# A quantised feed-forward layer: who writes the second bias, and how the outputs and rounding passes are shared between VectorE and ScalarE

## The chip, the core and the metric

One core of a Trainium2 chip. Its engines run at the same time and wait for each other by semaphores: TensorE (PE, matrix products into the eight accumulator banks), VectorE (DVE), ScalarE (ACT), GpSimd (POOL) and SyncE (SP, which issues the transfers here). The metric is the device time of one execution in microseconds, the median over runs; less is better.

## What is computed

The program is two layers on 2048 tokens of width 256: a gated network with a mixture of experts, then an adapter with a layer norm and a quantised feed-forward network. The change touches only the last part, which the reference gives as:

```python
def _quant_per_tensor(x):
    scale = jnp.maximum(jnp.max(jnp.abs(x)), MIN_RANGE) / QP      # QP = 127
    return (_ste_round(x / scale), scale)

def _qlinear(x2d, w, b):
    xq, sx = _quant_per_tensor(x2d)
    wq, sw = _quant_per_tensor(w)
    out = jnp.matmul(xq, wq.T) + b[None, :]
    return out * (sw * sx)

h = _qlinear(x.reshape(-1, D), w1, b1)        # 256 -> 1024
h = jax.nn.gelu(h, approximate=False)
o = _qlinear(h, w2, b2)                       # 1024 -> 256, bias added before the scale
# the result is x (the residual) + o
```

The scale of `h` needs the largest magnitude of all 2048 x 1024 values, so the second product cannot begin before the first one and its GELU are complete.

## The kernel before

The last stage is spread over `ffn1_sp`, `ffn1_pool`, `ffn1_act`, `ffn1_dve` and `ffn1_pe`. Every engine follows its own list of instructions in program order. `h_all` holds the hidden values, feature on the partition, as 8 chunks `f` of 128 features by 2048 tokens.

First product and GELU. PE fills four banks of one half of PSUM (`halves[f % 2]`) for each `f` (L1784), ACT reads them with GELU into `h_all` (L1691), and DVE takes the largest magnitude of each piece (L1737), then of all (L1740). PE then spreads this one number over the partitions (`max_everywhere`, L1770, into the last bank `halves[1][:, 3, :]`, called `pR`), and DVE reads it and works out the step and its inverse (`step_here`, L1707 to L1709). This is `hmax`; the same was done for the input as `xmax` (L1715).

Bias as products. The second product accumulates on banks that already hold the bias `b2`. `bias_parts` on POOL splits `b2` into three bfloat16 parts (L1668, L1670), and `add_bias` on PE puts them in each of the eight banks by three products with one row (L1790, 24 in all). Six of the banks are done ahead of the `hmax` product, the last two behind it. Between them stand `keep_warm` products (L212), whose result nobody reads.

Second product, in 16 units `u` = (chunk `f`, half of the tokens `c`), first all `f` for `c` = 0. For each unit DVE scales and rounds 1024 columns by adding a large number (`grid_h`, L1747), then either DVE (`back_h`, L1752; units `ON_DVE`) or ACT (L1697; units `ON_ACT`) subtracts it again into bfloat16 `hq`, and PE adds eight products of 256 columns, two for each of four batches `b` (L1818). After unit 7 the batches 0 to 3 are complete, after unit 15 the batches 4 to 7.

Outputs. A batch of `BY_POOL` is scaled out of its bank by ACT (L1703, at the place in ACT's list that `SCALED_AT` gives) and its residual is added by POOL (L1678). A batch of `BY_DVE` is done by DVE in one pass (L1764), behind all of its rounding work. SP stores the batches in `STORE_ORDER` (L1660).

The lines that set this order:

```python
ON_DVE = [1, 4, 9, 12, 15]
BY_POOL = [0, 1, 2, 3, 5]
SCALED_AT = {10: (0, 1), 11: (2,), 13: (3,), 14: (5,)}
BY_DVE = [4, 6, 7]
STORE_ORDER = [0, 1, 2, 3, 4, 6, 5, 7]
```

Of the kernel before, what the change touches and what calls it, by code (L numbers as in the profile page):

```python
# [16 lines left out]
P = 128  # L17
# [38 lines left out]
def build(nc, x, xT, itokA, itokC, Wi0, Wi1, Wo, sWi0, sWi1, sWo, g0, g1T, gamma0, beta0, routerT, guT, dnT,  # L56
# [35 lines left out]
    with ExitStack() as ctx:  # L92
# [1474 lines left out]
        def adapt_pe(pe):  # L1567
# [62 lines left out]
        b2_link, b2_done = sem("b2_link"), sem("b2_done")  # L1630

        b2_parts = [bet[0:1, n * D // 2:(n + 1) * D // 2].bitcast(BF16) for n in range(2)] + [
            row[0:1, 0:D // 2].bitcast(BF16)]
        b2_left = row[0:1, D:2 * D]
# [6 lines left out]
        ON_DVE = [1, 4, 9, 12, 15]  # L1641
        ON_ACT = [u for u in range(2 * FC) if u not in ON_DVE]
        BY_POOL = [0, 1, 2, 3, 5]
        SCALED_AT = {10: (0, 1), 11: (2,), 13: (3,), 14: (5,)}
        BY_DVE = [4, 6, 7]
# [16 lines left out]

        def bias_parts(pool):
            lk = linker(pool, b2_link)
            pool.wait_ge(ffn1_in, FFN1_LOADS)
            left = b2_sb[0:1, :]
            for n in range(3):
                lk(nc.gpsimd.tensor_copy(b2_parts[n], left))  # L1668
                if n < 2:
                    lk(nc.gpsimd.tensor_tensor(b2_left, left, b2_parts[n], ALU.subtract))  # L1670
                    left = b2_left
            nc.gpsimd.memset(b2_left[:, 0:1], 0.0).then_inc(b2_done, 1)
# [7 lines left out]
        def ffn1_act(act):  # L1680
            nc.scalar.activation(tiny[:, 52:53], iota_p[:, :], ACT.Gelu)
            act.wait_ge(r1_done, 1)
            nc.scalar.activation(x3q[:, :, 0:CH], x3T[:, :, 0:CH], ACT.Copy, bias=-MAGIC).then_inc(q1_act, 1)
            act.wait_ge(s1_done, 1)
            for n, (f, a, b) in enumerate(GELU):
                if n == 1:
                    act.wait_ge(r1_done, 3)
                    nc.scalar.activation(x3q[:, :, 2 * CH:3 * CH], x3T[:, :, 2 * CH:3 * CH], ACT.Copy,
                                         bias=-MAGIC).then_inc(q1_act, 1)
                act.wait_ge(mm1_done, MM1.index((f, (b - 1) // 2)) + 1)  # L1690
                nc.scalar.activation(h_all[:, f, a * CH:b * CH],  # L1691
                                     halves[f % 2][:, a:b, :].rearrange("p b n -> p (b n)"),
                                     ACT.Gelu, bias=b1s[:, f:f + 1], scale=s1).then_inc(g_done, b - a)
            for u in ON_ACT:
                f, c = UNITS[u]
                act.wait_ge(rh_done, u + 1)
                nc.scalar.activation(hq[:, f, c * HT:(c + 1) * HT], h_all[:, f, c * HT:(c + 1) * HT], ACT.Copy,  # L1697
                                     bias=-MAGIC).then_inc(qh_act, 1)
                for b in SCALED_AT.get(u, ()):
                    act.wait_ge(s2_done, 1)  # L1700
                    act.wait_ge(acc_done, b + 1)
                    bank = halves[b // 4][:, b % 4, :].rearrange("p (t d) -> p t d", t=TB)
                    nc.scalar.activation(X3[:, b * TB:(b + 1) * TB, :], bank, ACT.Copy, scale=s2).then_inc(sc_done, 1)  # L1703
# [7 lines left out]
        def ffn1_dve(dve):  # L1711
# [37 lines left out]
            def back_h(u):  # L1749
# [3 lines left out]
                                ALU.subtract).then_inc(qh_dve, 1)  # L1753
            for u in range(2 * FC):
# [5 lines left out]
            dve.wait_ge(s2_done, 1)  # L1760
            for b in BY_DVE:
                dve.wait_ge(acc_done, b + 1)
                bank = halves[b // 4][:, b % 4, :].rearrange("p (t d) -> p t d", t=TB)
                v.scalar_tensor_tensor(X3[:, b * TB:(b + 1) * TB, :], bank, s2, X[:, b * TB:(b + 1) * TB, :],  # L1764
                                       ALU.mult, ALU.add).then_inc(o_done, 1)
# [6 lines left out]
        def ffn1_pe(pe):  # L1772
# [15 lines left out]
            def add_bias(bank):  # L1788
                for n in range(3):
                    nc.tensor.matmul(bank.rearrange("p (t d) -> p t d", t=2), ones_h[0:1, :],  # L1790
                                     b2_parts[n].unsqueeze(1).to_broadcast([1, 2, D]), start=(n == 0), stop=False,
                                     skip_group_check=True)
            pe.wait_ge(b2_done, 1)
            pe.wait_ge(g_done, gelu_ready(FC - 2, 4))
            for n in range(3):
                add_bias(halves[0][:, n, :])
            keep_warm(pe, pL[1], 6)
            pe.wait_ge(g_done, gelu_ready(FC - 1, 2))
            for n in range(2):
                add_bias(halves[1][:, n, :])  # L1800
            pe.wait_ge(g_done, gelu_ready(FC - 1, 3))
            add_bias(halves[1][:, 2, :])
            keep_warm(pe, pL[1], 4)
            pe.wait_ge(g_done, gelu_ready(FC - 1, 4))
            max_everywhere(pe, hmax, pR, ht_rdy, hd_dn)
            add_bias(halves[0][:, 3, :])
            pe.wait_ge(rh_done, 1)
            add_bias(halves[1][:, 3, :])
# [12 lines left out]
            for u, (f, c) in enumerate(UNITS):  # L1821
                ready(u)
# [6 lines left out]
        with nc.Block() as blk:  # L1829
# [7 lines left out]
            def _(pool):  # L1837
                moe_pool(pool)
                adapt_pool(pool)
                bias_parts(pool)  # L1840
# [55 lines left out]
```

## Time and profile before

| what | us |
|---|---|
| runs | 596.22 (median), 596.17, 599.38 |
| the profiled execution, its own time | 598.88 |
| span of its trace, first to last instruction | 597.1 |
| PE busy in the span | 549.8 |
| DVE busy | 425.2 |
| ACT busy | 304.4 |
| POOL busy | 225.9 |

The stage that the change touches takes the last tenth of the span: its first GELU starts at 539.03, the last one ends at 557.77, the last unit of the second product starts on PE at 585.06, and the last store is issued at 588.2. Times in the trace are counted from the start of the span. Instructions on PE overlap: the start of the next one, not the length of one, tells its rate. The clock granted to PE is given as a share: 1.00 is 2.4 GHz, 0.50 is 1.2 GHz.

### The profile page before, as it was taken

What the parts mean: (1) busy time and instruction counts of PE and PEld (TensorE: products, weight loads), DVE (VectorE), ACT (ScalarE), POOL (GpSimd) and SP (SyncE); (2) the same over time, 40 slices, a digit from 0 to 9 for tenths busy, and PEclk for the clock granted to TensorE, in tenths of its full rate; (3) what the DMA queues carried; (4) which work ended last, traced back from release to release, by engine and by line L of the source; (5) the groups of instructions that cost most, each with busy time, mean ns of one, the idle gap of its engine ahead of it and who ended that gap; (6) DMA issues with size and microseconds to landing.
All of it is one profiled execution on the core that took longest, in us unless ns stands there. A gap on an engine that the chain in (4) does not pass through costs nothing.

```text
span 597.1 us, 12477 instructions
## 1 busy us (share of the span) xinstructions
PE 549.8 (92%) x4082; PEld 408.5 (68%) x4083; DVE 425.2 (71%) x831; ACT 304.4 (51%) x470; POOL 225.9 (38%) x279
## 2 busy tenths in 40 slices
PE   7899999999998999989699779998999998988991
PEld 4788888888897888868366546665666664643371
DVE  2979988887989889998378545544446662988693
ACT  4857664656555564645444323443333333678380
POOL 2000131505035550555536484744445541830022
PEclk9999999999999999989799988999999999999687
DMA  7995246273544526443310171226332214400003
GB/s 251 315 327 204 76 149 218 78 227 139 168 164 159 184 80 220 142 143 90 89 36 20 46 247 38 56 65 203 80 89 62 63 45 159 141 0 1 1 22 120
DMA packets 58659, 73.36 MB, mean 123 GB/s; under 512 B 15796, under 2 KB 48948, under 8 KB 58612
## 3 DMA queue, kind: packets, MB, share of 16 engines
q1 hardware_dynamic: 53844, 62.42, 32.6%
q0 software_dynamic: 4768, 10.30, 5.6%
q8 instruction: 31, 0.51, 0.3%
q14 instruction: 16, 0.13, 0.1%
HBM read 60.94 MB, written 11.76 MB: 122 GB/s over the span
## 4 chain that ended last, share of the span: by engine, by line
PE 54%; DVE 16%; issue 11%; POOL 9%; ACT 6%; DMA 2%; SPq 0%; POOLq 0%; ACTq 0%; DVEq 0%
PE psum_half L1375 5%; PE psum_half L1376 5%; PE psum_half L1377 5%; PE psum_half L916 4%; PE psum_half L918 4%; PE psum_half L917 4%; DVE ffn_area L820 3%; PE psum_half L1398 3%; PE psum_half L1400 3%; PE psum_half L1399 3%; PE psum_half L1385 2%; DVE moe_area L820 2%; DVE hid_hl L810 2%; DVE hid L802 2%; PE psum_half L939 2%
## 5 line engine op out<-in xcount | busy, mean ns | idle before, releaser
L916 PE MATMUL psum_half<-xt_area,ffn_area 128*128 128x256 f16 x512 | 139.5, 273 | 1.9 <-DVE ffn_area L787 1.4
L918 PE MATMUL psum_half<-xt_area,ffn_area 128*128 128x256 f16 x512 | 139.6, 273 | 0.0
L917 PE MATMUL psum_half<-xt_area,ffn_area 128*128 128x256 f16 x512 | 139.5, 273 | 0.0
L939 PE MATMUL psum_half<-ffn_area,hid_hl 128*128 128x256 f16 x256 | 70.3, 275 | 5.7 <-ACT E_out L565 5.6
L602 ACT ACTIVATE gelu_g<-psum_half 128x512 f32<-128x512 f32 x64 | 37.9, 592 | 73.4 <-PE psum_half L918 73.3
L942 PE MATMUL psum_half<-ffn_area,hid_hl 128*128 128x256 f16 x256 | 70.4, 275 | 0.0
L941 PE MATMUL psum_half<-ffn_area,hid_hl 128*128 128x256 f16 x256 | 70.4, 275 | 0.0
L1375 PE MATMUL psum_half<-moe_area,ffn_area 128*128 x156 | 60.7, 389 | 6.0 <-DVE ffn_area L1238 4.9
L820 DVE SCALAR_TENSOR_TENSOR ffn_area<-stage,ffn_area 128x1024 f16<-128x1024 f32 x46 | 60.8, 1338 | 3.0 <-ACT ffn_area L615 2.3
L1376 PE MATMUL psum_half<-moe_area,ffn_area 128*128 x156 | 60.7, 389 | 0.0
L1377 PE MATMUL psum_half<-moe_area,ffn_area 128*128 x156 | 60.5, 388 | 0.0
L1253 DVE SCALAR_TENSOR_TENSOR hid<-psum_half,book,gelu_g 128x512 f32<-128x512 f32 x39 | 29.3, 750 | 42.5 <-PE psum_half L1377 42.5
L802 DVE SCALAR_TENSOR_TENSOR hid<-psum_half,gelu_g 128x512 f32<-128x512 f32 x64 | 44.1, 689 | 20.5 <-ACT gelu_g L602 18.4
L916 PEld LDWEIGHTS psum_half<-xt_area,ffn_area 128*128 128x128 f16 x512 | 50.6, 99 | 8.3 <-DVE ffn_area L787 1.7
L917 PEld LDWEIGHTS psum_half<-xt_area,ffn_area 128*128 128x128 f16 x512 | 50.1, 98 | 6.5
L619 ACT ACTIVATE hid_hl<-hid 128x512 f16<-128x512 f32 x64 | 39.9, 624 | 27.9 <-DVE hid L802 27.0
L918 PEld LDWEIGHTS psum_half<-xt_area,ffn_area 128*128 128x128 f16 x512 | 50.1, 98 | 5.8
L459 POOL TENSOR_TENSOR tiny<-tiny 128x2 f32<-128x2 f32 x8 | 5.7, 714 | 124.3 <-DVE tiny L652 124.3
L810 DVE TENSOR_TENSOR hid_hl<-hid,hid_hl 128x512 f16<-128x512 f32 x64 | 43.8, 685 | 7.4 <-ACT hid_hl L619 7.4
L1398 PE MATMUL psum_half<-moe_area,hid_hl 128*128 x156 | 43.7, 280 | 4.8 <-DVE hid_hl L1262 4.7
L615 ACT ACTIVATE ffn_area<-stage 128x1024 f16<-128x1024 f32 x46 | 47.3, 1048 | 0.0
L1400 PE MATMUL psum_half<-moe_area,hid_hl 128*128 x156 | 43.7, 280 | 0.0
(257 smaller groups left out, 1157.7 us busy)
## 6 DMA issues: line engine op xcount, KB each, us to landing
stage<-in_Wi SPq DMA_DIRECT2D x16, 1024.0 KB, 4.9
stage<-in_guT SPq DMA_DIRECT2D x8, 1024.0 KB, 5.8
stage<-in_Wo SPq DMA_DIRECT2D x7, 1024.0 KB, 6.4
ffn_area<-moe_rows SPq DMA_DIRECT2D x16, 256.0 KB, 4.5
xt_area<-in_dnT SPq DMA_DIRECT2D x6, 512.0 KB, 7.2
xb_sb<-in_x SPq DMA_DIRECT2D x8, 256.0 KB, 2.8
residual_rows<-xb_sb SPq DMA_DIRECT2D x8, 256.0 KB, 7.2
xn_rows<-XN SPq DMA_DIRECT2D x8, 256.0 KB, 7.5
```

The source lines that it names most:

```text
L820: nc.vector.scalar_tensor_tensor(flat3(lo), src, scale, flat3(hi), ALU.mult, ALU.subtract).then_inc(conv_lo, 1)
L916: nc.tensor.matmul(o, wh[:, k, f], XTh[:, k, tok], start=(k == 0), stop=False)
L917: nc.tensor.matmul(o, wh[:, k, f], XTl[:, k, tok], start=False, stop=False)
L918: last = nc.tensor.matmul(o, wl[:, k, f], XTh[:, k, tok], start=False, stop=(k == KD - 1))
L939: nc.tensor.matmul(pD[:, t, 0:D], hh, woh[:, f, :], start=(p % PAIRS == 0 and c == 0), stop=False)
L941: nc.tensor.matmul(pD[:, t, 0:D], hh, wol[:, f, :], start=False, stop=False)
L942: last = nc.tensor.matmul(pD[:, t, 0:D], hl, woh[:, f, :], start=False, stop=(p % PAIRS == PAIRS - 1 and c == 1))
L1375: nc.tensor.matmul(bank[:, :], xgT[:, 0, k, :], wh, start=(k == 0), stop=False)
L1376: nc.tensor.matmul(bank[:, :], xgT[:, 1, k, :], wh, start=False, stop=False)
L1377: last = nc.tensor.matmul(bank[:, :], xgT[:, 0, k, :], wl, start=False, stop=(k == KD - 1))
L1398: nc.tensor.matmul(o, hT[:, 0, k, :], wh, start=(k == 0), stop=False)
L1400: last = nc.tensor.matmul(o, hT[:, 0, k, :], wl, start=False, stop=(k == KE - 1))
```

## The change

- `bias_parts` on POOL and the 24 one-row products of `add_bias` on PE are gone. ACT writes `b2` (already in SBUF on every partition, `b2_sb`) into the banks with one Copy of 128x512 each: seven banks right behind its last GELU, the eighth (`last_bank`, where `hmax` was spread) ahead of the rounding pass of unit 5, when PE has signalled `bank_free`.
- PE now waits for the last GELU, runs ten `keep_warm` products, the `hmax` product, waits for the first `grid_h`, runs four more and one product whose start leaves the last bank ready to be added to, and then waits for the bias (`bias_in`) at the first unit of each half.
- DVE keeps two rounding passes (units 1 and 6) in place of five (1, 4, 9, 12, 15); ACT has fourteen in place of eleven.
- DVE now makes the outputs of batches 0 to 3 as well, one behind each of the `grid_h` of units 11 to 14. ACT and POOL keep batch 5 only, ACT's part behind unit 15.

```diff
-        ON_DVE = [1, 4, 9, 12, 15]
+        ON_DVE = [1, 6]
-        BY_POOL = [0, 1, 2, 3, 5]
-        SCALED_AT = {10: (0, 1), 11: (2,), 13: (3,), 14: (5,)}
-        BY_DVE = [4, 6, 7]
+        BY_POOL = [5]
+        SCALED_AT = {2 * FC - 1: (5,)}
+        OUT_AT = {11: 0, 12: 1, 13: 2, 14: 3}
+        BY_DVE = [0, 1, 2, 3, 4, 6, 7]
...
-        def bias_parts(pool):
-            lk = linker(pool, b2_link)
-            pool.wait_ge(ffn1_in, FFN1_LOADS)
-            left = b2_sb[0:1, :]
-            for n in range(3):
-                lk(nc.gpsimd.tensor_copy(b2_parts[n], left))
-                if n < 2:
-                    lk(nc.gpsimd.tensor_tensor(b2_left, left, b2_parts[n], ALU.subtract))
-                    left = b2_left
-            nc.gpsimd.memset(b2_left[:, 0:1], 0.0).then_inc(b2_done, 1)
...
+            def write_bias(bank):
+                nc.scalar.activation(bank.rearrange("p (t d) -> p t d", t=TB), b2_sb.unsqueeze(1).to_broadcast([P, TB, D]),
+                                     ACT.Copy).then_inc(bias_in, 1)
+            act.wait_ge(g_done, gelu_ready(FC - 1, 4))
+            for n in range(4):
+                write_bias(halves[0][:, n, :])
+            for n in range(3):
+                write_bias(halves[1][:, n, :])
             for u in ON_ACT:
                 f, c = UNITS[u]
+                if u == 5:
+                    act.wait_ge(bank_free, 1)
+                    write_bias(last_bank)
...
             for u in range(2 * FC):
                 grid_h(u)
                 if u in ON_DVE:
                     back_h(u)
                 if u == 2:
                     v.tensor_tensor(s2, hstep, wstep[:, 1:2], ALU.mult).then_inc(s2_done, 1)
-            dve.wait_ge(s2_done, 1)
-            for b in BY_DVE:
...
+                if u in OUT_AT:
+                    row_out(OUT_AT[u])
+            for b in BY_DVE[len(OUT_AT):]:
+                row_out(b)
...
-            pe.wait_ge(b2_done, 1)
-            pe.wait_ge(g_done, gelu_ready(FC - 2, 4))
-            for n in range(3):
-                add_bias(halves[0][:, n, :])
-            keep_warm(pe, pL[1], 6)
-            pe.wait_ge(g_done, gelu_ready(FC - 1, 2))
-            for n in range(2):
-                add_bias(halves[1][:, n, :])
-            pe.wait_ge(g_done, gelu_ready(FC - 1, 3))
-            add_bias(halves[1][:, 2, :])
-            keep_warm(pe, pL[1], 4)
             pe.wait_ge(g_done, gelu_ready(FC - 1, 4))
+            keep_warm(pe, last_bank, 10)
             max_everywhere(pe, hmax, pR, ht_rdy, hd_dn)
-            add_bias(halves[0][:, 3, :])
             pe.wait_ge(rh_done, 1)
-            add_bias(halves[1][:, 3, :])
+            keep_warm(pe, last_bank, 4)
+            nc.tensor.matmul(last_bank.rearrange("p (a b) -> p a b", a=4), ones_h[:, :],
+                             ones_h[:, :].unsqueeze(1).to_broadcast([P, 4, P]), start=True, stop=True).then_inc(bank_free, 1)
...
             for u, (f, c) in enumerate(UNITS):
+                if f == 0:
+                    pe.wait_ge(bias_in, (c + 1) * 4)
                 ready(u)
```

## Rows read from the trace of the kernel before

**Rows 1.** The page: granted clock of PE by slice, and the chain that ended last.
```profile
PEclk9999999999999999989799988999999999999687
PE 54%; DVE 16%; issue 11%; POOL 9%; ACT 6%; DMA 2%; SPq 0%; POOLq 0%; ACTq 0%; DVEq 0%
```

**Rows 2.** Waits, 560 to 597.2: engine, line, awaited: us in total, times, longest.
```profile
DVE spread L1707 <- PE psum_half L1770: 5.5, 1, 5.5
ACT moe_area L1703 <- PE psum_half L1818: 3.0, 1, 3.0
PE psum_half L1818 <- DVE ffn_area L1752: 1.2, 1, 1.2
```

**Rows 3.** Timeline, 553 to 566: start, us, engine, line, operation, count [idle before].
```profile
553.43 1.90 PE L1784 MATMUL psum_half<-moe_area,g_sb 128*128 128x512 bf16 x8 [0.26 <-ACT moe_area L1691]
556.31 1.45 ACT L1691 ACTIVATE moe_area<-psum_half,spread 128x512 f32<-128x512 f32 x2
560.26 0.17 DVE L1740 TENSOR_REDUCE spread<-amax 128x1 f32<-128x14 f32 x1
563.55 1.89 PE L212 MATMUL psum_half<-ones_h 128*128 128x512 bf16 x4
565.22 0.64 PE L1770 MATMUL psum_half<-ident,spread 128*128 128x128 f32 x2
565.90 0.29 DVE L1707 TENSOR_REDUCE spread<-psum_half 128x1 f32<-128x128 f32 x1 [5.46 <-PE psum_half L1770]
```

**Rows 4.** Timeline, PE, where the input's maximum was spread.
```profile
534.74 0.49 PE L1770 MATMUL psum_half<-ident,spread 128*128 128x128 f32 x2 [0.90 <-DVE spread L1715]
535.07 2.32 PE L212 MATMUL psum_half<-ones_h 128*128 128x512 bf16 x10
```

**Rows 5.** Windows: us, then busy time of PE, PEld, DVE, ACT, POOL; granted clock; DMA.
```profile
342.00:343.00 1.00, 0.29 (x2) 0.20 (x2) 0.00 (x0) 0.00 (x0) 0.69 (x2) 1.00 0.46 141
343.00:344.00 1.00, 1.00 (x7) 0.72 (x6) 0.40 (x1) 0.38 (x1) 0.98 (x2) 0.54 0.12 19
557.00:558.00 1.00, 1.00 (x6) 0.34 (x5) 1.00 (x2) 0.76 (x2) 0.00 (x0) 1.00 0.00 0
558.00:559.00 1.00, 1.00 (x4) 0.34 (x3) 1.00 (x2) 0.00 (x0) 0.00 (x0) 0.56 0.00 0
571.00:572.00 1.00, 1.00 (x8) 0.71 (x7) 1.00 (x2) 0.45 (x1) 0.00 (x0) 0.61 0.00 0
```

**Rows 6.** Timeline, PE, behind its pauses elsewhere.
```profile
342.71 0.44 PE L1362 MATMUL psum_half<-ident,ffn_area 128*128 128x128 f32 x2 [2.12 <-DMA ffn_area<-xn_rows,book]
541.24 1.90 PE L1784 MATMUL psum_half<-moe_area,g_sb 128*128 128x512 bf16 x8 [1.46 <-ACT moe_area L1688]
```

**Rows 7.** Timeline, 567 to 587, second product: PE and ACT.
```profile
567.39 1.06 ACT L1697 ACTIVATE ffn_area<-moe_area 128x1024 bf16<-128x1024 f32 x1 [9.64 <-DVE moe_area L1747]
568.81 5.10 PE L1818 MATMUL psum_half<-E_out,ffn_area 128*128 128x256 bf16 x32
569.45 2.00 ACT L1697 ACTIVATE ffn_area<-moe_area 128x1024 bf16<-128x1024 f32 x2 [1.00 <-DVE moe_area L1747]
572.23 5.10 ACT L1697 ACTIVATE ffn_area<-moe_area 128x1024 bf16<-128x1024 f32 x5 [0.78 <-DVE moe_area L1747]
573.74 3.66 PE L1818 MATMUL psum_half<-XN,ffn_area 128*128 128x256 bf16 x32
585.06 1.05 PE L1818 MATMUL psum_half<-XN,ffn_area 128*128 128x256 bf16 x8 [1.22 <-DVE ffn_area L1752]
```

**Rows 8.** Timeline, 571 to 588, second product: DVE and POOL.
```profile
571.45 3.40 DVE L1747 TENSOR_SCALAR moe_area<-moe_area,spread 128x1024 f32<-128x1024 f32 x5
577.99 6.47 POOL L1678 TENSOR_TENSOR moe_area<-moe_area,stage 128x512 f32<-128x512 f32 x4 [43.87 <-ACT moe_area L1703]
578.21 5.12 DVE L1747 TENSOR_SCALAR moe_area<-moe_area,spread 128x1024 f32<-128x1024 f32 x3
583.37 1.64 DVE L1752 TENSOR_SCALAR ffn_area<-moe_area 128x1024 bf16<-128x1024 f32 x1
585.57 2.07 DVE L1764 SCALAR_TENSOR_TENSOR moe_area<-psum_half,spread,stage 128x512 f32<-128x512 f32 x3 [0.57 <-PE psum_half L1818]
```

**Rows 9.** Groups by line and shape: nearest to ACT's new Copy, whole span.
```profile
L619 ACT ACTIVATE hid_hl<-hid 128x512 f16<-128x512 f32 x64 | 39.9, 624 | 27.9 <-DVE hid L802 27.0 <-PE psum_half L942 0.8
L565 ACT ACTIVATE E_out<-psum_half 128x512 f32<-128x512 f32 x8 | 4.6, 580 | 0.0
```

**Rows 10.** One line's instructions: DVE's last layer-norm pass, ns min/median/max.
```profile
L1553 DVE TENSOR_SCALAR moe_area<-moe_area,mv_all,rstd_all x4: 398/434/823, 530.0 to 531.7; 128x256 f32<-128x256 f32 x4
```

More of the change, by code:

```diff
@@ L1629, in build @@
                              "o_done", "o_pool", "s2_done", "sc_done", "out_stored"))
[L1630 to L1634, printed above, removed]
+        bias_in, bank_free = sem("bias_in"), sem("bank_free")
+        last_bank = halves[1][:, 3, :]
         GELU = [(0, 0, 2), (1, 0, 2), (0, 2, 4), (1, 2, 4)] + [(f, a, a + 2) for f in range(2, 4) for a in (0, 2)] + [
@@ L1753, in back_h, with row_out @@
                                 ALU.subtract).then_inc(qh_dve, 1)
+            def row_out(b):
+                dve.wait_ge(s2_done, 1)
+                dve.wait_ge(acc_done, b + 1)
+                bank = halves[b // 4][:, b % 4, :].rearrange("p (t d) -> p t d", t=TB)
+                v.scalar_tensor_tensor(X3[:, b * TB:(b + 1) * TB, :], bank, s2, X[:, b * TB:(b + 1) * TB, :],
+                                       ALU.mult, ALU.add).then_inc(o_done, 1)
             for u in range(2 * FC):
@@ L1759, in ffn1_dve @@
                     v.tensor_tensor(s2, hstep, wstep[:, 1:2], ALU.mult).then_inc(s2_done, 1)
-            dve.wait_ge(s2_done, 1)
-            for b in BY_DVE:
[L1762 to L1765, printed above, removed]
+                if u in OUT_AT:
+                    row_out(OUT_AT[u])
+            for b in BY_DVE[len(OUT_AT):]:
+                row_out(b)
         def max_everywhere(pe, part, bank, rdy, dn):
@@ L1786, in ffn1_pe @@
                 last.then_inc(mm1_done, 1)
-            def add_bias(bank):
-                for n in range(3):
-                    nc.tensor.matmul(bank.rearrange("p (t d) -> p t d", t=2), ones_h[0:1, :],
-                                     b2_parts[n].unsqueeze(1).to_broadcast([1, 2, D]), start=(n == 0), stop=False,
-                                     skip_group_check=True)
-            pe.wait_ge(b2_done, 1)
-            pe.wait_ge(g_done, gelu_ready(FC - 2, 4))
-            for n in range(3):
-                add_bias(halves[0][:, n, :])
-            keep_warm(pe, pL[1], 6)
-            pe.wait_ge(g_done, gelu_ready(FC - 1, 2))
-            for n in range(2):
-                add_bias(halves[1][:, n, :])
-            pe.wait_ge(g_done, gelu_ready(FC - 1, 3))
-            add_bias(halves[1][:, 2, :])
-            keep_warm(pe, pL[1], 4)
             pe.wait_ge(g_done, gelu_ready(FC - 1, 4))
+            keep_warm(pe, last_bank, 10)
             max_everywhere(pe, hmax, pR, ht_rdy, hd_dn)
-            add_bias(halves[0][:, 3, :])
             pe.wait_ge(rh_done, 1)
-            add_bias(halves[1][:, 3, :])
+            keep_warm(pe, last_bank, 4)
+            nc.tensor.matmul(last_bank.rearrange("p (a b) -> p a b", a=4), ones_h[:, :],
+                             ones_h[:, :].unsqueeze(1).to_broadcast([P, 4, P]), start=True, stop=True).then_inc(bank_free, 1)
             def ready(u):
@@ L1839, in _ @@
                 adapt_pool(pool)
-                bias_parts(pool)
                 ffn1_pool(pool)
```

## Prediction

> **What bounds the kernel now.** I read the page first. Its chain is more than half PE, but that is an average over stages with other limits; the change touches only the end, where the granted clock also shows its lowest digits [rows 1]. So I went on to the waits of the end, its timeline, and the granted clock in slices of 1 us.
>
> Two places carry this stage. At the first, DVE has the maximum of the hidden values at 560.26 + 0.17 = 560.43, but reads the spread number only at 565.90, a wait of 5.46 us for PE [rows 2, 3]. PE is not idle then. It works through bias and warming products, and the clock falls to 1.2 GHz at about 558.1 (it averages 0.56 over that microsecond, 1.00 in the one before) [rows 5]; a warming product then takes (1.89 - 0.63)/3 = 0.42 us, against (2.32 - 0.38)/9 = 0.216 at 2.4 GHz [rows 3, 4]. Call the moment when DVE goes on T. Before, T = 565.90.
>
> The second place is the end of the second product. PE's last unit starts at 585.06 = T + 19.16, after a pause for DVE's pass L1752 [rows 2, 7]. DVE is late because its passes became slow: five rounding passes take 3.40 us at 571.45, one each (3.40 - 0.75)/4 = 0.66, with 0.75 for a single one; the last three take 5.12 us, 1.7 each, and the pass behind them 1.64. These four lie in the stretch in which POOL adds residuals, or directly behind it (577.99 to 584.46) [rows 8]. From 585.06 to the end of the span are 12.0 us: the outputs of batches 4 to 7, the stores and the closing of the program. The change leaves their work and their order as they are, so I carry these 12.0 us over.
>
> **Term 1, the bias split on POOL.** It goes, and with it a collision: DVE's last layer-norm pass took 0.82 where its fastest sister took 0.40 [rows 10], while POOL split the bias. The transposes that end the adapter wait for this pass. Between 0 and 0.4 us; I take 0.4, as nothing else covers that pass.
>
> **Term 2, up to T.** PE stops at 553.43 + 1.90 = 555.33 [rows 3] and now waits for the last GELU, which ends at 556.31 + 1.45 = 557.76 [rows 3]. I give the start of a loop 0.3 us. Ten warming products then take 2.2 us at 2.4 GHz or 4.2 at 1.2. At the high clock they end at 560.4, and the spread number comes as the input's did, in some 0.6 us (the product itself took 0.49 [rows 4]): T = 561.0. At the low clock they end at 562.3, and with 0.6 more T = 562.9. So T comes 4.9 or 3.0 us earlier.
>
> Which? The new pause of PE is 2.5 us. Elsewhere the clock fell soon after a pause of 2.12 us (to an average of 0.54 in the next microsecond), but not after one of 1.46 [rows 5, 6]. The new one is longer than the first. Ahead of the fall at 558.1 PE did run, though mostly on one-row products. I take a fall here as more likely than not, and some of the ten products may come before it.
>
> **Term 3, from T to the last unit.** ACT's seven bias writes are not in the trace. The nearest are copies of 128x512, 0.62 from SBUF and 0.58 from a bank [rows 9]: I take 0.6, so they run from 557.8 to 562.0. ACT's first rounding pass can start no earlier than T + 1.49 [rows 3, 7], which is 562.5 or 564.4, so they are hidden. The cover ends at 0.67 us a write at the high clock, 0.94 at the low one.
>
> After that ACT sets the pace. Its second pass starts where it did, T + 3.55, because DVE's list up to unit 2 is unchanged. Thirteen passes follow at (5.10 - 1.06)/4 = 1.01 each [rows 7], 13.2, plus one bias write, 0.6: unit 15 is ready at T + 17.4, 1.8 us earlier than T + 19.16.
>
> DVE must keep ahead. From T + 3.5 it has 13 rounding passes of 0.66, one back pass of 0.6 and four outputs of 0.7 (three take 2.07 [rows 8]): 12.0 us, T + 15.5, against T + 16.3 when ACT wants the last. Three back passes leave DVE (1.9 us), four outputs come (2.8), and the slowing by POOL goes (4 x 1.0); that slack of 0.8 hides them. The new wait in DVE's list is batch 0's output behind unit 11, which needs PE through unit 7: ACT delivers unit 7 at T + 9.2 and DVE gets there at T + 10.1. Queued behind it are the last four rounding passes, which ACT waits for; if PE is late there, all is late.
>
> PE starts the units at T + 2.9 at the high clock (five products behind the first rounding pass cost 1.1) and at T + 4.0 at the low one (2.1, with the loop 0.4 more). A unit of eight takes 0.87 at 2.4 GHz (32 in 3.66 less the overlap) and 1.70 at 1.2. Before, the first four units took 4.8 us, since the clock rose only at about 571.6 [rows 5, 7]. If this repeats, the last unit starts at T + 4.0 + 4.8 + 11 x 0.87 = T + 18.4, a gain of 0.8 and not 1.8, and DVE's wait for batch 0 (T + 11.7 in place of 10.1) says nearly the same. The new wait of ACT for `bank_free` costs nothing: it is met at T + 4.0, and ACT arrives at T + 6.6. PE's waits for `bias_in` are met too.
>
> **What a slow DVE pass is.** Rows 8 show the slowing only where POOL's additions are. The Trainium skill, "SBUF — State Buffer", section "SBUF: two separate sides", calls the port pair that VectorE and GpSimd share an exclusive lock: a VectorE pass in its two-port mode waits out a whole GpSimd operation. By that rule all of the slowing goes; without it, if the slowing stayed, the last unit would come about 1.5 us later than I have it. The trace agrees with the rule as far as it goes: 1.7 against 0.75 us. It shows no such pass slowed in this stretch without POOL.
>
> **The cases.** Both clocks high: 0.4 + 4.9 + 1.8 = 7.1 us. Low at one of the places only: 0.4 + 4.9 + 0.8 = 6.1 if it is the second, and about 0.4 + 3.6 + 1.8 = 5.8 if it falls within the ten products and is up again; I take 5.9. Low at both: 0.4 + 3.0 + 0.8 = 4.2.
>
> **The rivals.**
> - *DVE stays slow* (no effect of the change on its passes). Its list would end at about T + 15.5 + 3 x 1.0 = T + 18.5, unit 15 would be ready at T + 19.6, 0.4 later than before: 0.4 + 3.0 - 0.4 = 3.0 us of gain. For it: the slow passes also run beside PE at full clock. Against: so do the 0.66 ones [rows 7, 8].
> - *The bias writes are dear.* At 1.05 us each, what ACT needs for twice the columns, they end at 565.2; the first rounding pass is 0.8 (low clock) to 2.7 us (high) late. Gain 3.4 to 4.4.
> - *Slower: the clock stays low through the second product.* Fifteen units at 1.70 put the last one at T + 4.0 + 25.5 = 562.9 + 29.5 = 592.4, 7.3 us later than before; less 0.4 it is 6.9 us slower. Each further unit at the low clock costs 0.83, so it decides from five more such units on. Against it: before, the clock rose within 3 us of the first unit, and at the low clock PE would be busy without a pause again.
> - *The bias was no hindrance*, since PE would wait for DVE anyway: excluded for 5.46 us of it, as it was DVE that waited.
>
> **How the numbers follow.** The sum stands against the profiled execution, 598.88 us (span 597.1), which gives 598.88 - 5.9 = 593.0 for the middle case. The median shown is 2.66 lower, and with it the middle case gives 590.3. I cannot see where the faster runs save these 2.66 us. If the clock fell later in them, some of the gain is already theirs. I place a third of the difference in this stage: 590.3 + 0.9 = 591.2. The ends are 596.22 - 7.1 = 589.1, opened to 588.8 for a cheaper start, and 598.88 - 4.2 = 594.7.
>
> Chances: both clocks high 0.22, one of them low 0.36, both low 0.25; DVE stays slow 0.07; dear bias writes 0.04; slower by the clock 0.04; something else 0.02. About 1% is what a measurement of this kernel can tell from no change; that is a time below 590.3 or above 602.2. The first case gives most of its 0.22 to faster and the second 0.17: 0.37. Slower: 0.05. The rest, 0.58, is a gain that is real but under 1%.
>
> **What the profile after would show.** Term 1: the last pass on the layer-norm line near 0.4. Term 2: DVE's wait for the spread product down from 5.5 to between 0.6 and 2.5, with the granted clock from 558 to 562 deciding which. Term 3: no rounding pass on DVE above 0.8 us before the last output; ACT without a pause from its second pass to unit 15; seven bias writes of 0.6 ending by 562.0. I would be wrong if PE's clock were low in more than four units, if DVE waited for batch 0 by more than 1.5 us, or if bias writes ran above 0.9 us.

## The result, and the profile after

The changed kernel takes 591.92 us (median of 10 runs, 591.13 to 595.38), the kernel before, run beside it, 597.59 (10 runs, 593.75 to 599.99). The ratio is 0.9913, with a 95% interval of 0.9887 to 0.9939: 5.2 us, a gain of 0.9%. A second set of runs gave 592.54 against 597.36, ratio 0.9921 (0.9897 to 0.9945). The forecast was 591.2 in a range of 588.8 to 594.7, with 0.58 on a difference of under 1%.

The traces differ by more: spans of 597.1 and 589.8 us, 7.3 apart. Why 7.3 and 5.2 are both right is the subject of the last experiments (e9 to e11).

The timeline of the changed kernel around the spread maximum, to set beside [rows 3] (start, us, engine, line, operation, count, idle before). Line numbers have moved: L1739 is the old L1740, L1706 the old L1707, L1773 the old L1770.

```profile
552.73 1.90 PE L1787 MATMUL psum_half<-moe_area,g_sb 128*128 128x512 bf16 x8 [0.27 <-ACT moe_area L1678]
557.18 2.32 PE L212 MATMUL psum_half<-ones_h 128*128 128x512 bf16 x10 [2.55 <-ACT moe_area L1678]
559.56 0.17 DVE L1739 TENSOR_REDUCE spread<-amax 128x1 f32<-128x14 f32 x1
559.78 0.49 PE L1773 MATMUL psum_half<-ident,spread 128*128 128x128 f32 x2 [0.28 <-DVE spread L1739]
560.31 0.29 DVE L1706 TENSOR_REDUCE spread<-psum_half 128x1 f32<-128x128 f32 x1 [0.58 <-PE psum_half L1773]
```

PE now waits for DVE and not DVE for PE: the ten warming products are over at 559.50, before the maximum is there, and DVE's wait is 0.58 us where it was 5.46 [rows 3]. T is 560.31.

ACT and DVE in the second product, beside [rows 7] and [rows 8]:

```profile
557.09 3.71 ACT L1683 ACTIVATE psum_half<-gam 128x512 f32<-128x512 f32 x7
561.80 1.06 ACT L1696 ACTIVATE ffn_area<-moe_area 128x1024 bf16<-128x1024 f32 x1 [1.00 <-DVE moe_area L1746]
571.25 0.75 DVE L1757 SCALAR_TENSOR_TENSOR moe_area<-psum_half,spread,stage 128x512 f32<-128x512 f32 x1 [0.66 <-PE psum_half L1807]
574.56 0.74 DVE L1746 TENSOR_SCALAR moe_area<-moe_area,spread 128x1024 f32<-128x1024 f32 x1
575.88 0.74 DVE L1746 TENSOR_SCALAR moe_area<-moe_area,spread 128x1024 f32<-128x1024 f32 x1
576.66 1.06 ACT L1696 ACTIVATE ffn_area<-moe_area 128x1024 bf16<-128x1024 f32 x1 [0.26 <-DVE moe_area L1746]
```

The seven bias writes cost (3.71 - 0.58)/6 = 0.52 us each and end at 560.80, a microsecond before ACT's first rounding pass can begin. The last rounding passes of DVE take 0.74, where three took 5.12 before. And there is the new wait in DVE's list: batch 0's output stands 0.66 us for PE, and behind it ACT waits 0.26 for each of the last two roundings.

PE and its clock, beside [rows 5] and [rows 7]. First the timeline, then windows (us, busy time of PE, PEld, DVE, ACT, POOL, granted clock, DMA):

```profile
563.07 5.23 PE L1807 MATMUL psum_half<-E_out,ffn_area 128*128 128x256 bf16 x32
568.13 3.66 PE L1807 MATMUL psum_half<-XN,ffn_area 128*128 128x256 bf16 x32
571.63 3.66 PE L1807 MATMUL psum_half<-E_out,ffn_area 128*128 128x256 bf16 x32
575.12 3.70 PE L1807 MATMUL psum_half<-XN,ffn_area 128*128 128x256 bf16 x32
```
```profile
558.00:559.00 1.00, 1.00 (x6) 0.52 (x6) 1.00 (x3) 1.00 (x3) 0.00 (x0) 1.00 0.00 0
562.00:563.00 1.00, 1.00 (x5) 0.23 (x4) 0.97 (x2) 0.86 (x1) 0.00 (x0) 0.93 0.00 0
563.00:564.00 1.00, 1.00 (x6) 0.73 (x6) 1.00 (x4) 0.14 (x1) 0.00 (x0) 0.50 0.00 0
566.00:567.00 1.00, 1.00 (x10) 0.81 (x8) 0.96 (x2) 1.00 (x2) 0.00 (x0) 0.86 0.00 0
```

The clock held through the pause of 2.55 us and the ten products, and fell at about 562.9, after PE's second pause (1.63 us, for DVE's first rounding pass). It was low until about 566.3. From its first unit at 563.07 to the end of its last product at 578.82 PE never stands for more than 0.05 us, so in the end PE sets the pace, though barely: ACT's last rounding pass ends at 576.66 + 1.06 = 577.72, and PE's last unit starts at 577.77. That is T + 17.46, against T + 19.16 before. The tail is what it was: 10.98 us from PE's last product to the end of the span, 10.99 before.

### The profile page after: what moved, and what is told of

Its sections match the earlier page's. It is cut to its first block, busy times and chain, and to the rows that moved or that the text cites. A ratio compares the mean times of both kernels' runs of the same rounds, so it can differ in the third digit from the quotient of the medians.

```text
span 589.8 us, 12443 instructions
## 1 busy us (share of the span) xinstructions
PE 539.4 (91%) x4063; PEld 405.7 (69%) x4064; DVE 421.3 (71%) x832; ACT 309.2 (52%) x477; POOL 217.0 (37%) x269
## 4 chain that ended last, share of the span: by engine, by line
PE 50%; issue 18%; DVE 15%; POOL 7%; ACT 3%; DMA 3%; SPq 1%; POOLq 0%; ACTq 0%; DVEq 0%
PE psum_half L1375 5%; PE psum_half L1377 5%; PE psum_half L1376 5%; PE psum_half L916 4%; PE psum_half L918 4%; PE psum_half L917 4%; DVE ffn_area L820 3%; PE psum_half L1398 3%; PE psum_half L1400 3%; PE psum_half L1399 3%; PE psum_half L1385 2%; DVE moe_area L820 2%; DVE hid_hl L810 2%; DVE hid L802 2%; PE psum_half L939 2%
## 5 line engine op out<-in xcount | busy, mean ns | idle before, releaser
L1398 PE MATMUL psum_half<-moe_area,hid_hl 128*128 x156 | 43.5, 279 | 4.8 <-DVE hid_hl L1262 4.7
L1169 ACT ACTIVATE gelu_g<-psum_half,book 128x512 f32<-128x512 f32 x39 | 26.8, 687 | 32.2 <-PE psum_half L1377 31.4
```

The costliest lines, as they stand in the source:

```text
L1398: nc.tensor.matmul(o, hT[:, 0, k, :], wh, start=(k == 0), stop=False)
```

## The experiments

Times of one execution differ by several microseconds whatever the kernel, as will be seen, and a part of it lies ahead of this stage, which begins between 531.75 and 536.11 us in the thirteen traces. So each trace is also read by its parts: DVE's wait for the spread maximum, then the time from T to the end of PE's last product, and "the stage", from DVE's maximum of the input (L1715, 534.52 + 0.16 = 534.68 in the kernel before; 533.98 in the changed one) to the end of the span. In all thirteen traces the stretch from there to DVE's maximum of the hidden values is 25.74 or 25.75 us, and the tail behind PE's last product 10.95 to 11.03.

| kernel | median us (runs) | ratio to before, 95% | wait | T to PE's end | stage |
|---|---|---|---|---|---|
| before, first trace | 597.59 (10) | | 5.46 | 20.21 | 62.4 |
| changed | 591.92 (10) | 0.9887 to 0.9939 | 0.58 | 18.51 | 55.8 |
| e1, new bias, old shares | 593.82 (12) | 0.9931 to 0.9987 | 0.58 | 20.22 | 57.5 |
| e2, old bias, new shares | 596.64 (12) | 0.9972 to 1.0040 | 4.89 | 19.09 | 60.7 |
| e3, 128-row bias products | 594.38 (12) | 0.9947 to 0.9997 | 1.50 | 20.21 | 58.5 |
| e4, additions on POOL again | 592.59 (12) | 0.9906 to 0.9959 | 0.58 | 19.83 | 57.2 |
| e5, first pause filled | 591.07 (6) | 0.9861 to 0.9930 | 0.58 | 18.53 | 55.9 |
| e6, no warming products | 591.16 (6) | 0.9866 to 0.9941 | 0.95 | 19.42 | 57.1 |
| e7, both pauses filled, lists shifted | 590.31 (6) | 0.9860 to 0.9931 | 0.57 | 17.84 | 55.1 |
| e8, changed, again | 592.54 (11) | 0.9897 to 0.9945 | 0.58 | 18.52 | 55.8 |

The kernel before ran beside each set: 597.59 with the changed kernel, 596.94 (35 runs) with e1 to e4, 597.36 (16 runs) with e5 to e8.

**e1: the new bias alone.** The changed kernel with the shares of before.

```diff
-        ON_DVE = [1, 6]
-        BY_POOL = [5]
-        SCALED_AT = {2 * FC - 1: (5,)}
-        OUT_AT = {11: 0, 12: 1, 13: 2, 14: 3}
-        BY_DVE = [0, 1, 2, 3, 4, 6, 7]
+        ON_DVE = [1, 4, 9, 12, 15]
+        BY_POOL = [0, 1, 2, 3, 5]
+        SCALED_AT = {10: (0, 1), 11: (2,), 13: (3,), 14: (5,)}
+        OUT_AT = {}
+        BY_DVE = [4, 6, 7]
```

> The changed kernel's bias (written by ScalarE, no one-row products, no split on GpSimd), with the shares of before: five rounding passes on VectorE, residuals of batches 0 to 3 by GpSimd. Theory (two parts that add up: the wait for the spread maximum, and VectorE slowed by GpSimd): VectorE's wait for the spread maximum falls from 5.5 us to 0.6 to 2.5, and from there to the last unit it stays near 19.2 us, with rounding passes of 1.7 us again; 3 to 5 us faster than before. Rival (the output part carries the gain, the bias products were nearly hidden): within 1 us of before.

The wait is 0.58 us and T to PE's end is 20.22, to a hundredth what it was before. The timeline of DVE and POOL shows the slow passes again:

```profile
574.75 5.12 DVE L1746 TENSOR_SCALAR moe_area<-moe_area,spread 128x1024 f32<-128x1024 f32 x3
579.90 1.63 DVE L1751 TENSOR_SCALAR ffn_area<-moe_area 128x1024 bf16<-128x1024 f32 x1
574.52 6.47 POOL L1665 TENSOR_TENSOR moe_area<-moe_area,stage 128x512 f32<-128x512 f32 x4 [41.38 <-ACT moe_area L1702]
```

In the stage that is 4.9 us less than the first trace of before; by the medians it is 3.1 us, by the ratio of 0.9959 2.4. The theory of two parts that add up holds in the trace; by time the part is at or just under the low end of the 3 to 5 us expected. (Against the mean wait of the kernel before over four traces, 4.36 us, the trace gives 3.8; see e9 to e11.)

**e2: the new shares alone.** The kernel before, with the change's four lists and its `row_out` in DVE's loop; the bias products stay.

```diff
-        ON_DVE = [1, 4, 9, 12, 15]
-        BY_POOL = [0, 1, 2, 3, 5]
-        SCALED_AT = {10: (0, 1), 11: (2,), 13: (3,), 14: (5,)}
-        BY_DVE = [4, 6, 7]
+        ON_DVE = [1, 6]
+        BY_POOL = [5]
+        SCALED_AT = {2 * FC - 1: (5,)}
+        OUT_AT = {11: 0, 12: 1, 13: 2, 14: 3}
+        BY_DVE = [0, 1, 2, 3, 4, 6, 7]
```

> The kernel before with only the shares moved: two rounding passes on VectorE, outputs of batches 0 to 3 by VectorE; the bias products stay. Theory: the wait for the spread maximum stays long (it was 5.5 us), the time from there to the last unit falls from 19.2 to about 17.5 us, all rounding passes at 0.75 us; 1.5 to 2 us faster than before. Rival (the pass slowing has another cause than GpSimd): passes of 1.7 us remain and the last unit comes at 19.5 us.

All sixteen rounding passes are at 0.75 us, and T to PE's end is 19.09, 1.1 less than before; 1.7 were expected. PE sets the pace, at half clock for its first four units, which here took 5.5 us (567.04 to 572.54). The median does not show a gain (1.0006, 0.9972 to 1.0040), so by time this part alone is unproven; its mechanism is seen in the trace only. The two parts together are worth more than their sum (4.9 + 1.1 against 6.6), as the shares only pay in full when PE is early and soon at the high clock. This last step rests on one trace of e2: in the four traces of the kernel before, the first four units took 4.9 to 5.6 us, so the 0.6 us may also be the execution's.

**e3: the same number of bias products, with 128 rows.** The kernel before; each one-row product is replaced by one of ones that uses all rows. This leaves the real bias out of the result.

```diff
-                    nc.tensor.matmul(bank.rearrange("p (t d) -> p t d", t=2), ones_h[0:1, :],
-                                     b2_parts[n].unsqueeze(1).to_broadcast([1, 2, D]), start=(n == 0), stop=False,
+                    nc.tensor.matmul(bank.rearrange("p (a b) -> p a b", a=4), ones_h[:, :],
+                                     ones_h[:, :].unsqueeze(1).to_broadcast([P, 4, P]), start=(n == 0), stop=False,
```

> The kernel before, where each of the 24 one-row bias products is a product of 128 rows and 512 columns of ones: same count, same columns, same places, more of the array at work. The bias in the output is wrong by this (it leaves out the real one). Theory A (one-row products let the clock fall, and the low clock makes the queue ahead of the spread product late): the granted clock stays 1.00 to the spread product and VectorE waits 0.6 to 1.5 us in place of 5.5; 3 to 5 us faster than before. Theory B (it is the mere number of products in the queue): the clock falls as before or the wait stays above 4 us; time as before.

```profile
557.00:558.00 1.00, 1.00 (x6) 0.48 (x5) 0.97 (x3) 0.00 (x0) 0.00 (x0) 1.00 0.00 0
558.00:559.00 1.00, 1.00 (x7) 0.45 (x5) 0.07 (x1) 0.00 (x0) 0.00 (x0) 1.00 0.00 0
560.00:572.00 12.00, 10.68 (x88) 7.90 (x88) 11.79 (x21) 9.00 (x10) 0.33 (x1) 1.00 0.01 2
```
```profile
556.35 2.11 PE L1790 MATMUL psum_half<-ones_h 128*128 128x512 bf16 x9
558.29 1.03 PE L212 MATMUL psum_half<-ones_h 128*128 128x512 bf16 x4
559.58 0.29 DVE L1707 TENSOR_REDUCE spread<-psum_half 128x1 f32<-128x128 f32 x1 [1.50 <-PE psum_half L1770]
```

The windows from 552 on give a granted clock of 1.00 up to PE's last product, which ends at 579.79, and DVE waits 1.50 us. So the 5.46 us were not the count of the products. About 0.9 us was (1.50 less the 0.58 that the spread itself takes); the other 4.0 came from the low clock, and PE had the same number of columns to work through in both kernels, one row high in the one and 128 in the other. The median moved by less than the 3 to 5 us expected: 2.6 us by the medians, 1.7 by the ratio (0.9972, 0.9947 to 0.9997). The first trace of before had a long wait; against the mean wait of its four traces, 4.36 us (e9 to e11), e3 gains 2.9. The 1.00 of e3 is that of one trace.

**e4: additions on POOL put back beside DVE.** The changed kernel; the sums go to dead space and nobody waits for them.

```diff
+            for n in range(4):
+                pool.wait_ge(rh_done, 13)
+                dead = xt_area[:, :].bitcast(F32)
+                nc.gpsimd.tensor_tensor(dead[:, n * 512:n * 512 + 512], dead[:, 2048:2560], dead[:, 2560:3072], ALU.add)
             for n, b in enumerate(BY_POOL):
```

> The changed kernel, with four additions of 128x512 on GpSimd put beside VectorE's last rounding passes, in dead space; nobody waits for them. Theory (GpSimd's additions block VectorE's passes): four of the passes from unit 13 on take 1.6 to 1.8 us in place of 0.75, and the last unit starts 2 to 4 us later than the 17.4 us behind the spread maximum that the changed kernel has. Rival (the passes were slow because of PE at full rate, the stores or reads of the banks): passes stay at 0.75 us and the time is that of the changed kernel, about 591.9.

```profile
570.52 6.31 POOL L1665 TENSOR_TENSOR xt_area<-xt_area 128x512 f32<-128x512 f32 x4 [41.74 <-DVE moe_area L1750]
571.01 1.33 DVE L1750 TENSOR_SCALAR moe_area<-moe_area,spread 128x1024 f32<-128x1024 f32 x1
572.26 0.74 DVE L1761 SCALAR_TENSOR_TENSOR moe_area<-psum_half,spread,stage 128x512 f32<-128x512 f32 x1
572.92 1.10 DVE L1750 TENSOR_SCALAR moe_area<-moe_area,spread 128x1024 f32<-128x1024 f32 x1
573.95 0.74 DVE L1761 SCALAR_TENSOR_TENSOR moe_area<-psum_half,spread,stage 128x512 f32<-128x512 f32 x1
574.61 1.10 DVE L1750 TENSOR_SCALAR moe_area<-moe_area,spread 128x1024 f32<-128x1024 f32 x1
```

The slow passes come back with POOL: 1.33, 1.10 and 1.10 us in place of 0.74, and PE's end 1.3 us later. The median, 592.59, is not told apart from that of the changed kernel, so this rests on the trace. That POOL slows them is shown. Its size was mis-guessed (1.6 to 1.8, and 2 to 4 us). The rows say why: the outputs, which read a bank, keep their 0.74 us while an addition runs, so part of each addition passes beside them and the next rounding pass waits only for the rest. Before, rounding pass followed on rounding pass, and each waited out nearly a whole addition.

**e5: PE's first pause filled.** The changed kernel, with nine idle products ahead of the last GELU's end in a bank whose bias comes later, which ACT then waits for.

```diff
+                if n == 3:
+                    act.wait_ge(fill_done, 1)
                 write_bias(halves[0][:, n, :])
...
+            pe.wait_ge(g_done, gelu_ready(FC - 2, 4))
+            keep_warm(pe, pL[1], 8)
+            nc.tensor.matmul(pL[1].rearrange("p (a b) -> p a b", a=4), ones_h[:, :],
+                             ones_h[:, :].unsqueeze(1).to_broadcast([P, 4, P]), start=True, stop=True).then_inc(fill_done, 1)
             pe.wait_ge(g_done, gelu_ready(FC - 1, 4))
             keep_warm(pe, last_bank, 10)
```

> The changed kernel with nine more idle products on TensorE in its 2.5 us pause ahead of the last GELU's end. Theory (a fall of the clock after the pause costs now and then 1 to 2 us ahead of the spread maximum, and a slow first part of the second product): the granted clock stays 1.00 up to the spread product in this trace, VectorE waits 0.6 us; 0.3 to 1 us faster than the changed kernel in the median. Rival (the pause does no harm): same time as the changed kernel, and the clock falls in the second pause, behind the spread product, all the same.

Trace and stage are those of the changed kernel (wait 0.58, PE's end 18.53, stage 55.9), and the clock fell behind the spread product all the same, to 0.62 in the microsecond from 562. The median of six runs is 591.07, against 592.54 for e8 beside it, but the intervals overlap. The rival fits the trace; whether the filling helps in other executions stays open.

**e6: no warming products at all.**

```diff
-            keep_warm(pe, last_bank, 10)
...
-            keep_warm(pe, last_bank, 4)
```

> The changed kernel without the ten and the four idle products around the spread product (TensorE rests from its last first-layer product to the second product, but for the spread product and the one that readies the last bank). Theory: nothing queues ahead of the spread product, so VectorE waits 0.6 to 0.9 us whatever the clock, but the second product starts at half clock and stays there for 3 to 7 us: its last unit at 17.5 to 20 us behind the spread maximum, 0 to 2 us slower than the changed kernel. Rival (the idle products cost more than they give, since at half clock the ten take 4.2 us): 0.5 to 1 us faster.

```profile
558.41 0.77 PE L1773 MATMUL psum_half<-ident,spread 128*128 128x128 f32 x2 [5.25 <-DVE spread L1739]
560.74 0.61 PE L1794 MATMUL psum_half<-ones_h 128*128 128x512 bf16 x1 [1.56 <-DVE moe_area L1746]
```

After a pause of 5.25 us the clock is low (0.50 from 557 on), and the spread takes 0.95 us and not 0.58 (0.6 to 0.9 were expected). The clock stays low until 567.2, through nearly all of the first four units, and PE's end is at T + 19.42, 0.9 later than with the warming products: the trace gives the theory. The median of six, 591.16, shows no loss; 1.3 us of stage is less than the spread of six runs can tell.

**e7: a version meant to beat both.** The changed kernel with both pauses of PE filled, the last two bank writes in ACT's pause ahead of unit 2, and the shares below. The lines that fill the first pause are those of e5 and are left out here.

```diff
-        ON_DVE = [1, 6]
-        OUT_AT = {11: 0, 12: 1, 13: 2, 14: 3}
+        ON_DVE = [1, 6, 11]
+        OUT_AT = {12: 0, 13: 1, 14: 2, 15: 3}
...
-            for n in range(3):
+            for n in range(2):
                 write_bias(halves[1][:, n, :])
...
-                if u == 5:
+                if u == 2:
+                    act.wait_ge(fill2_done, 1)
+                    write_bias(halves[1][:, 2, :])
                     act.wait_ge(bank_free, 1)
                     write_bias(last_bank)
...
             max_everywhere(pe, hmax, pR, ht_rdy, hd_dn)
+            keep_warm(pe, halves[1][:, 2, :], 6)
+            nc.tensor.matmul(halves[1][:, 2, :].rearrange("p (a b) -> p a b", a=4), ones_h[:, :],
+                             ones_h[:, :].unsqueeze(1).to_broadcast([P, 4, P]), start=True, stop=True).then_inc(fill2_done, 1)
             pe.wait_ge(rh_done, 1)
-            keep_warm(pe, last_bank, 4)
```

> A version meant to be faster than both: the changed kernel with both pauses of TensorE filled, the last two bank writes of ScalarE moved into its pause of 1 us ahead of unit 2, three rounding passes on VectorE (units 1, 6, 11), and VectorE's outputs of batches 0 to 3 one unit later. Theory (ScalarE's list of rounding passes sets the pace once the clock is high): last unit at 16.2 to 16.6 us behind the spread maximum in place of 17.4, VectorE's wait 0.6 us, first four units in 3.5 us and not 5; 1 to 2 us faster than the changed kernel. Rival (TensorE at half clock sets the pace): no faster than the changed kernel.

```profile
562.12 3.96 PE L1817 MATMUL psum_half<-E_out,ffn_area 128*128 128x256 bf16 x32 [0.79 <-ACT ffn_area L1700]
576.20 1.05 PE L1817 MATMUL psum_half<-XN,ffn_area 128*128 128x256 bf16 x8 [0.27 <-ACT ffn_area L1700]
```

The granted clock is 1.00 from 552 to PE's last product. In the five traces that have PE's pause behind the spread product as in the change (changed, e1, e4, e5, e8) it fell 0.1 to 1.0 us after PE had started again. The first four units take 3.9 us and not 5.1 (3.5 were expected), and PE waits again, for ACT, which waits for DVE 0.21 us once and about 0.26 us three times. The last unit starts at T + 16.79: 0.67 us gained, where 0.8 to 1.2 were expected, because DVE's outputs between its last roundings now set the pace (ACT follows each of those roundings). This is the shortest stage of all, 55.1 us, and the lowest median, 590.31, but its interval (0.9860 to 0.9931) overlaps that of e8. That it beats the changed kernel is likely by the trace and not shown by time.

**e8: the changed kernel once more.**

> The changed kernel once more, on the same chip as the three others and with a trace of another execution. Theory: 0.8 to 1% faster than before; the wait for the spread maximum may be anything from 0.6 to 2.5 us, as the clock falls sooner or later after the pause.

The stage is 55.8 us again. In this trace the clock fell at another moment (0.56 in the microsecond from 562 and high again within that from 565); PE started its units later, at T + 3.41 and not 2.76, and did the first four in 4.43 us and not 5.06. The sum is the same 7.8. In these two traces, what the low stretch takes from PE is lost once, in the idle products or in the real ones.

**e9 to e11: the kernel before, three more executions.** Unchanged code.

> The kernel before, traced in another execution. Theory (the clock falls sooner or later in the stretch of one-row products, from one execution to the next): VectorE's wait for the spread maximum lies anywhere between 1.5 and 7 us, with the granted clock falling at another moment between 557 and 561; all other parts of this stage repeat within 0.2 us. Rival (the fall is tied to the program): 5.4 to 5.5 us again.

> As e9_before_second, a third execution of the kernel before: the theory wants a wait that differs from the other two by more than 0.3 us in at least one of the looks; the rival wants 5.4 to 5.5 us in all.

> As e9_before_second, a fourth execution of the kernel before, so that the wait has a mean over four: with the theory the mean should be 1.5 to 2.5 us below 5.5, since the medians of before and after differ by some 5.2 us and the two traces by 7.3.

| trace of before | span | wait | T to PE's end | stage |
|---|---|---|---|---|
| first [rows 3, 7] | 597.1 | 5.46 | 20.21 | 62.4 |
| e9 | 595.2 | 5.30 | 20.23 | 62.3 |
| e10 | 591.9 | 1.81 | 20.29 | 58.8 |
| e11 | 595.1 | 4.85 | 20.28 | 61.9 |

The three new executions ran on one chip and took 597.09, 593.73 and 596.92 us; one more beside them took 591.97. In e10 the clock fell only behind the spread product, which ends at 560.60, by the windows at about 561:

```profile
559.00:560.00 1.00, 1.00 (x5) 0.31 (x4) 0.00 (x0) 0.00 (x0) 0.00 (x0) 1.00 0.00 0
560.00:561.00 1.00, 1.00 (x7) 0.58 (x5) 0.33 (x2) 0.00 (x0) 0.00 (x0) 0.99 0.00 0
561.00:562.00 1.00, 0.59 (x2) 0.00 (x0) 0.93 (x3) 0.00 (x0) 0.00 (x0) 0.50 0.00 0
```
```profile
558.66 0.17 DVE L1740 TENSOR_REDUCE spread<-amax 128x1 f32<-128x14 f32 x1
560.64 0.29 DVE L1707 TENSOR_REDUCE spread<-psum_half 128x1 f32<-128x128 f32 x1 [1.81 <-PE psum_half L1770]
```

The wait is 1.81 us, near the 1.50 of e3, whose clock did not fall here. In e9 (the first line) and e11 it fell earlier:

```profile
556.00:557.00 1.00, 1.00 (x5) 0.39 (x4) 1.00 (x2) 0.00 (x0) 0.00 (x0) 0.76 0.00 0
557.00:558.00 1.00, 1.00 (x5) 0.23 (x3) 1.00 (x2) 0.00 (x0) 0.00 (x0) 0.64 0.00 0
```

As the slices behind these two give 0.50, a share of 0.76 in a slice of 1 us means that the clock fell 0.52 us into it. Read so, it fell 2.3 us ahead of DVE's maximum in the first trace, 2.1 in e9, 1.7 in e11 and in e2, and 2.2 us behind it in e10; the waits are 5.46, 5.30, 4.85, 4.89 and 1.81. The earlier the fall, the longer the wait. So the cost of the bias products hangs on when the clock falls, and that changes from one execution to the next: a mean of 4.36 us over four traces (1.1 below the first; 1.5 to 2.5 below had been expected). The rest of the stage repeats within 0.1 us. And the first trace of before was long for a second reason: its stage began at 534.68, that of the other three at 532.9 to 533.2, on code that the change does not touch.

The account then is this. By the stage, the changed kernel (55.8 in both traces) gains 61.4 - 55.8 = 5.6 us on the mean of four. To this comes 0.46 us ahead of the stage (next section), so about 6.0 us. Measured were 5.2, with an interval of 3.6 to 6.8 that holds the 6.0.

## Why the prediction was right, point by point

**What bounds the stage**: right. Taken alone, each of the two places gave up its own part of the trace (e1 the wait, e2 the slow passes).

**Term 1, the bias split on POOL, 0 to 0.4 us, taken as 0.4**: right, and with 0.46 us a little over its range. In the changed kernel the layer-norm passes of [rows 10] are

```profile
L1553 DVE TENSOR_SCALAR moe_area<-moe_area,mv_all,rstd_all x4: 397/407/413, 529.7 to 531.4; 128x256 f32<-128x256 f32 x4
```

and from the last L1535 to the start of the input's maximum it is 5.69 to 5.70 us in the seven traces without the split, 6.15 to 6.17 in the six with it: 0.46 us.

**Term 2, T earlier by 4.9 or 3.0 us**: the 4.9 came (T is 5.59 us earlier, 0.70 of it from before the stage). That the clock would more likely fall in or ahead of the ten products was wrong. In the four traces with this front part as it stands in the change (changed, e1, e4, e8) it held each time, and the wait was 0.58. I had set the pause of 2.5 us beside one of 2.12 us after which the clock had fallen [rows 6]. What stood ahead of that pause was another thing than here, products of 8 columns:

```profile
339.64 0.95 PE L875 MATMUL psum_half<-rw_sb,xnT 128*128 128x8 f32 x8
```

Whether they made the difference is not shown; the length of a pause alone did not tell, as the clock held over 2.55 us and fell after 1.63 in the same trace. That T came out at 4.9 has some luck in it: I had the ten products set it, and they end 0.23 us before DVE has its maximum (559.50 against 559.73). T is that maximum and 0.58 us for the spread, which my two ends, 560.4 and 560.43, happened not to tell apart.

**Term 3, from T to the last unit, T + 17.4 or T + 18.4**: it was T + 17.46, although the clock did fall at the second place. My middle case said 0.8 us of gain for that, and 1.7 came. The mis-sized terms are PE's start (T + 2.76, where I had T + 4.0) and the four units behind it (5.06 us, where I had 4.8; the 4.8 was itself read too low, as [rows 7] give 573.74 - 568.81 = 4.93, and by [rows 5] the clock rose at 571.8 and not 571.6). I had let the low clock cover the five products and still take its full toll of the units; e8 shows that it is paid once. The bias writes were 0.52 us and not 0.6, and hidden as predicted. Batch 0's output waited 0.66 us, as I had said that it might, but the slack of 0.8 us did not hide it: ACT stood 0.26 us ahead of unit 14 and again ahead of unit 15, where I wanted it without a pause. So the T + 17.46 is near my T + 17.4 by another way than mine. I had ACT alone set the pace at the high clock. In the trace PE, late by the low stretch, and ACT, late by its 0.52 us of waits, come out within 0.05 us of each other.

**What a slow DVE pass is**: POOL's additions, as predicted; e4 puts them back. The Trainium skill, "SBUF — State Buffer", section "SBUF: two separate sides", describes an exclusive lock on the port pair that VectorE and GpSimd share. The trace agrees, with passes of 1.33 and 1.10 us beside additions and 0.74 without, and with outputs that read a bank and only one tensor from SBUF and were not held (0.74).

**The sum against the median**: here two errors nearly cancel, and that is luck. The gain in the first traces was 7.1 us, 1.2 more than the 5.9 of my sum. Against that I took 1.8 us off the profiled execution (2.66 less 0.9) to come to the median. That the profiled execution was 2.66 us long rested on a median of three runs, 596.22; over ten runs the median is 597.59, and the execution was 1.3 us above it. The profiled execution less the whole 7.1 us is 591.8, next to the measured 591.92. As for where the first trace was long: against the other three its stage began some 1.6 us late, and its wait was 1.1 us above the mean of the four. Three more traces of the kernel before would have told this ahead of the forecast.

**The rivals.** DVE stays slow: excluded by the changed trace, where no pass takes more than 0.75 us, and by e2 and e4. Dear bias writes: 0.52 us each, excluded. A clock that stays low through the second product: it was low for some 3.4 us in the changed kernel and never beyond the first four units, even in e6. The case that came is by its clock the one that is low at the second place only, for which I had 6.1 us; by its gain it is the highest, 0.46 + 4.9 + 1.7 = 7.1 us in this trace.

## What to carry to other kernels

A queue of products that is short at the high clock can be the longest thing in the stage at the low one; look at the granted clock ahead of each one-number exchange, and take what is not needed for it out of TensorE's list. Put GpSimd's two-input additions beside VectorE's passes from a bank and one tensor in SBUF (0.74 or 0.75 us, with an addition beside them or not, in e4), or behind its work, and not beside its rounding passes from SBUF to SBUF. Before a change of 1% is sized from a trace, trace the kernel before a few times: here one wait was 1.8, 4.9, 5.3 and 5.5 us in four executions of the same code.

## What the runs showed of the hardware that was not expected

- Behind products with one row of weights TensorE's clock fell, behind products with 128 rows it did not. With 24 of the first kind it fell to 1.2 GHz between 556.5 and 561.0 us in all five traces; with 24 of the second, at the same places, it stayed at 2.4 GHz in the one trace taken (e3).
- The moment of that fall differs from one execution of a program to the next, on the same chip by more than 4 us when counted from DVE's maximum (e9 and e10), and with it the time of the program.
- ScalarE wrote 128x512 from SBUF into a bank in 0.58 us, 0.52 from start to start; its copies of this size into SBUF took 0.58 and 0.62 [rows 9].
- A GpSimd addition held VectorE's rounding passes (SBUF to SBUF) but not its passes from a bank and SBUF, which kept their 0.74 us (e4).
